# Zero-padding the 64-row keys and queries and the 65-column values of an attention to 128

### What is the reference?

```python
xn = _layernorm(x, ln1_g, ln1_b)
q = xn @ Wq                          # 16 heads of 64
k, v = jnp.split(xn @ Wkv, 2, axis=-1)   # 64 and 64
q = q.reshape(b, n, HEADS, DIM_HEAD).transpose(0, 2, 1, 3) * SCALE
sim = jnp.einsum('bhid,bjd->bhij', q, k)
attn = jax.nn.softmax(sim.astype(jnp.float32), axis=-1).astype(x.dtype)
out = jnp.einsum('bhij,bjd->bhid', attn, v)
out = out.transpose(0, 2, 1, 3).reshape(b, n, HEADS * DIM_HEAD)
return _layernorm(out @ Wo, ln2_g, ln2_b)
```

### What was edited?

The keys and the queries get 64 more partitions of zeros, so that the score matmul contracts 128 rows in place of 64. The values get 63 more columns of zeros per key chunk, so that the value matmul has 128 columns of weights and writes 128 partitions of pA. The zeros are written once by VectorE, ahead of everything that uses them. The tile ytA goes; sqs is used in its place. Everything else reads the same elements as before.

```diff
-                kT=sba("kT", [64, S], BF16),
-                vones=sba("vones", [128, KC * 65], BF16),
-                qhT=sba("qhT", [64, NH * 512], BF16),
+                kT=sba("kT", [128, S], BF16),
+                vones=sba("vones", [128, KC * 128], BF16),
+                qhT=sba("qhT", [128, NH * 512], BF16),
...
-                ytA=sba("ytA", [128, D], F32),
...
-        vset = E.v(lambda e: e.memset(A["vones"][:], 1.0), "VV")
+        vz = E.v(lambda e: e.memset(A["vones"][:], 0.0), "VV")
+        E.w("v", "VV", vz)
+        E.v(lambda e: e.memset(
+            A["vones"][:, :].rearrange("p (k c) -> p k c", c=128)[:, :, 64:65], 1.0))
+        E.v(lambda e: e.memset(A["kT"][64:128, :], 0.0))
+        vset = E.v(lambda e: e.memset(A["qhT"][64:128, :], 0.0), "VV")
+        st["pad_zero_vv"] = vset
...
-            out=A["vones"][:, kt * 65:kt * 65 + 64], in_=pA[2][:, 0:64]), "SS")
+            out=A["vones"][:, kt * 128:kt * 128 + 64], in_=pA[2][:, 0:64]), "SS")
...
-                A["kT"][0:64, kc * 128:(kc + 1) * 128],
-                A["qhT"][0:64, qoff:qoff + 512],
+                A["kT"][:, kc * 128:(kc + 1) * 128],
+                A["qhT"][:, qoff:qoff + 512],
...
-                pva[0:65, 0:512], A["vones"][:, kc * 65:kc * 65 + 65],
+                pva[:, 0:512], A["vones"][:, kc * 128:kc * 128 + 128],
...
+            E.w("t", "VV", st["pad_zero_vv"])
...
-        vy = E.v(lambda e, t=t: e.tensor_add(A["ytA"][:, 0:D], A["sqs"][:, 0:D],
+        vy = E.v(lambda e, t=t: e.tensor_add(A["sqs"][:, 0:D], A["sqs"][:, 0:D],
...
-        ln_tile(E, sh, A["ytA"][:, 0:D], resid[:, t * D:(t + 1) * D], i4 % 2,
+        ln_tile(E, sh, A["sqs"][:, 0:D], resid[:, t * D:(t + 1) * D], i4 % 2,
```

### What did one profiled run look like?

One profiled execution on the slowest core, in us unless ns is written; L12 is line 12 of the kernel. 1 busy time (PEld: TensorE's weight loads), 2 busy tenths in 40 slices (PEclk: granted clock), 3 DMA queues, 4 the chain that ended last, 5 costly groups with the idle time before them and its releaser, 6 DMA issues.

```text
span 8198.0 us, 67924 instructions; the slowest of 8 cores (8101.9 to 8198.0 us)
## 1 busy us (share of the span) xinstructions
PE 6248.3 (76%) x22235; PEld 2113.9 (26%) x22235; DVE 2516.9 (31%) x5339; ACT 2280.0 (28%) x3440; POOL 246.7 (3%) x428
## 2 busy tenths in 40 slices
PE   2399979969988996656621118898989898989896
PEld 2211211121111112222210013333433343334332
DVE  5401221121131112110134564343434343334334
ACT  1255345525534541101112112221212121212121
POOL 0000000000000000000001000000000000000000
PEclk9855555555555557778855559999999899899888
DMA  2100010010000003556530012233232223232322
GB/s 68 36 0 0 0 21 0 0 21 0 0 11 11 0 0 64 98 98 123 102 63 0 0 26 42 52 52 62 49 60 45 56 49 60 41 60 49 59 42 67
DMA packets 61633, 326.06 MB, mean 40 GB/s; under 512 B 7218, under 2 KB 7490, under 8 KB 46544
## 3 DMA queue, kind: packets, MB, share of 16 engines
q0 software_dynamic: 54400, 296.50, 20.3%
q1 hardware_dynamic: 6896, 25.23, 0.9%
HBM read 609.63 MB, written 8.39 MB: 75 GB/s over the span
## 4 chain that ended last, share of the span: by engine, by line
PE 70%; DVE 10%; DMA 8%; ACT 6%; issue 4%; POOL 1%; DVEq 0%; ACTq 0%; POOLq 0%; SPq 0%
PE pA L745 12%; PE pB L1486 12%; PE pB L723 11%; PE pA L1429 11%; PE pA L1436 5%; PE pB L1436 5%; DMA wgu<-guT 3%; DMA wobuf<-woT 3%; PE pB L832 3%; PE pB L1022 2%; PE pA L975 2%; ACT pTs L734 2%; PE pA L762 1%; DMA wibuf<-wiT 1%; PE pB L606 1%
## 5 line engine op out<-in xcount | busy, mean ns | idle before, releaser
L734 ACT ACTIVATE pTs<-pB,cbias 128x1024 bf16<-128x1024 f32 x1024 | 1133.7, 1113 | 1007.4 <-PE pB L723 1007.3
L1429 PE MATMUL pA<-x3T,wgu 128*128 128x512 bf16 x4096 | 1013.4, 392 | 239.4 <-DMA wgu<-guT 208.5
L745 PE MATMUL pA<-pTs,vones 128*65 128x512 bf16 x2048 | 1085.0, 633 | 69.3 <-ACT pTs L734 69.3
L723 PE MATMUL pB<-qhT,kT 64*128 64x512 bf16 x2048 | 1044.1, 618 | 0.5 <-ACT cbias L706 0.4
L1448 ACT ACTIVATE r7D<-pA,g7mb 128x512 f32<-128x512 f32 x512 | 351.8, 687 | 2406.8 <-PE pA L1436 1834.6
L1486 PE MATMUL pB<-dnTsb,actT 128*128 128x512 bf16 x4096 | 957.6, 395 | 72.0 <-DVE actT L1470 72.0
L758 DVE RECIPROCAL rrec<-pA 1x512 f32<-1x512 f32 x64 | 214.7, 3355 | 1749.5 <-PE pA L745 1749.5
L1429 PEld LDWEIGHTS pA<-x3T,wgu 128*128 128x128 bf16 x4096 | 383.8, 100 | 801.1 <-issue 487.8
L1458 DVE SCALAR_TENSOR_TENSOR t1D<-r7D,sgD 128x512 f32<-128x512 f32 x512 | 354.4, 692 | 765.6 <-ACT sgD L1453 765.6
L1486 PEld LDWEIGHTS pB<-dnTsb,actT 128*128 128x128 bf16 x4096 | 402.4, 101 | 619.7 <-issue 233.6
L1436 PE MATMUL pA<-x3T,wgu 128*128 128x512 bf16 x2048 | 506.8, 392 | 0.0
(11 more groups left out here) (229 smaller groups left out, 3722.8 us busy)
## 6 DMA issues: line engine op xcount, KB each, us to landing
wgu<-guT POOLq DMA_DIRECT2D x256, 512.0 KB, 5.1
wobuf<-woT POOLq DMA_DIRECT2D x64, 1024.0 KB, 10.1
wibuf<-wiT POOLq DMA_DIRECT2D x32, 1024.0 KB, 9.6
dnTsb<-dnT POOLq DMA_DIRECT2D x8, 4096.0 KB, 24.8
w<-w POOLq DMA_DIRECT2D x5, 2048.0 KB, 16.0
wbuf<-wq POOLq DMA_DIRECT2D x4, 2048.0 KB, 15.1
resid<-xb SPq DMA_DIRECT2D x4, 2048.0 KB
xst<-xb SPq DMA_DIRECT2D x16, 512.0 KB
```

The source lines that it names most:

```text
L723: r = E.t(lambda e, kc=kc, sub=sub, slot=slot, qoff=qoff: e.matmul(pB[slot][:, sub * 512:(sub + 1) * 512], A["kT"][0:64, kc * 128:(kc + 1) ...
L734: les[slot] = E.s(lambda e, slot=slot, pslot=pslot: e.activation(out=A["pTs"][:, pslot * 1024:(pslot + 1) * 1024], in_=pB[slot][:, 0:1024] ...
L745: r = E.t(lambda e, kc=kc, sub=sub, pslot=pslot, pva=pva: e.matmul(pva[0:65, 0:512], A["vones"][:, kc * 65:kc * 65 + 65], A["pTs"][:, pslo ...
L1429: E.t(lambda e, c8=c8, gid=gid, pg_ap=pg_ap, xoff=xoff: e.matmul(pg_ap, Dd["wgu"][gid % 2][:, c8 * 128:(c8 + 1) * 128], Dd["x3T"][:, c8 * ...
```

### How fast was the old version?

| | us |
|---|---|
| time before, median of 2 runs | 8420.42 (8279.33 to 8561.51) |
| the profiled execution's own time | 8199.58 |
| its span on the slowest core (core 4) | 8198.0 |
| TensorE matmuls, busy | 6248.3 (76%) |
| VectorE, busy | 2516.9 (31%) |
| ScalarE, busy | 2280.0 (28%) |

### Did it help?

Run time went down by 9.7%.

The changed kernel takes 7604.87 us in the median of 11 runs (7358.19 to 7934.24), the kernel before 8280.75 us in the median of 10 runs (8123.35 to 8561.51). The ratio is 0.9028 with a 95% interval of 0.8922 to 0.9133: it is faster by about 10%. That ratio leaves out executions in which the cores of a die were slowed by a lower clock, which the two medians contain, and so it is lower than the medians' own ratio. The profiled execution of the changed kernel took 7358.98 us.

The account below looks back on a forecast made before the run. TensorE at a low clock was taken to bound the attention, with ScalarE next. From about 8,240 us, saving 13 us x 64 heads = 840 us, less 40 us for clock and 10 us for zeroing, gave 7,450 us (7,300 to 7,720).

Parts of the forecast that it names:

- the clock, and not TensorE's idleness, was the limit: Attention: TensorE, busy 200.0 of 210 us at clock 0.50, sets the pace; the low clock doesn't come from idleness.
- the filled part of the array, rows and columns alike, holds the clock: Attention matmuls: addressed rows and columns, zero or not, set the clock; filling both makes a 512-column matmul add 0.22 us.
- The other leg: Expert stretch, granted 0.94: cited as evidence that the attention's low clock doesn't come from idleness.
- ScalarE would be the next limit: Attention: ScalarE's 1.113 us a pair of chunks becomes the limit; a head falls from 34.1 to 21 us.
- Handoffs: Attention, between engines: about 0.1 us for each pair of chunks within the 21 us head.
- The start of a head: Attention: the refill at the head's start, added with the epilogue's copy to ScalarE's 17.8 us a head.
- 16 exponentials: ScalarE's work in one attention head: 16 x 1.113 = 17.8 us.
- the four matmuls of a pair: TensorE's work for a pair of chunks in the attention at the high clock: 0.9 us.
- The deductions: Whole kernel: 40 us off the saving for a clock not full throughout, 10 us for zeroing.
- the Wo matmuls gain nothing: Wo matmuls after attention: they keep 64 rows and gain nothing, at 0.43 us each.
- The other side: Whole kernel: zeros don't count, matmuls keep their length, only zeroing is added; about 8,260 us, chance 0.09 within 2%.
- The starting point of 8,240 us: Whole kernel before the change: about 8,240 us, taken between the profiled execution and the faster timed run.

### Why was the prediction right, and where its step was off?

**What made it faster.** The score matmuls' contraction grew from 64 to 128 rows, and with it TensorE's granted clock in the attention went from 0.50 (1.2 GHz) to 0.99 (2.4 GHz). With the rows of the score matmuls padded alone the kernel took 7366.25 us; with the columns of the value matmuls padded alone it took 8108.35 us; with all layouts and zeroing kept but both matmuls narrow, 8150.67 us. The full change took 7358.98 us in its profiled execution. The zero rows count as rows: they add nothing to the result and release the clock all the same. TensorE's busy time per matmul in the attention fell from 0.50 us (528.75/1054) to 0.27 us (268.88/1014), and a head from 34.14 to 21.97 us.

**That the clock, and not TensorE's idleness, was the limit: right.** TensorE was busy 528.75 of 547 us in the first attention round at 0.50. The Trainium skill, "TensorE: Matmul & The Clock Gate", section "What's actually happening", says that the gate is set by how busy TensorE has been and that activity releases the throttle. Here the measurement decides against busy time alone: 97% busy at 64 rows stays low, and 78% busy (268.88 of 346 us) at 128 rows runs at 0.99.

**That the filled part of the array, rows and columns alike, holds the clock: wrong in half.** The prediction counted rows and columns of the addressed array. Only rows moved the clock: with the scores' rows padded alone it was 0.99, with the values' columns padded alone 0.50. In the stretches with Wo, where one kind of matmul runs with 128 columns throughout, 64 rows were granted 0.50 and 128 rows 0.88. For the forecast of the full change it made no difference, because it pads both, and that was luck. By this step padding only the scores and padding only the values had to come out alike, and they took 7366.25 and 8108.35 us. Still open is how rows are weighed in a mix: half of the matmuls (the values') had 128 rows before, and the attention ran low nonetheless.

**One piece of evidence was weaker than it looked.** The prediction read a clock of 0.83 at 39% busy, from 205 to 410 us of the kernel before, as proof that idleness doesn't hold the clock down. Up to about 320 us that stretch carries a printed clock of 1.00 that the matmuls contradict (shown in the last section). From 320 to 410 us TensorE was busy 41.33 of 90 us and was granted 0.60, still above the 0.50 of the attention at 97% busy, but not by much. The other leg, the expert stretch at 0.94 with matmuls of 128 rows, carries most of the argument.

**That ScalarE would be the next limit: right, and its size.** A head was put at 21 us and measured 21.97 us; the saving is 34.14 - 21.97 = 12.2 us a head in place of 13 us. Two terms were too small. Handoffs were put at 0.1 us a pair, 1.6 us a head; ScalarE waits 0.32 us seven times, 2.2 us, since the exponential's end starts value matmuls, then score matmuls, and only then the next exponential. The start of a head got about 1.0 us in the sum; it leaves ScalarE idle 1.32 us behind the last head's exponentials and 0.92 us behind the epilogue's copy, 2.2 us. One term was too large: 16 exponentials were put at 17.8 us by their listed mean, which overlaps, and keep ScalarE busy for 17.1 us (1094.7/64). TensorE was closer to being the limit than the forecast had it: the four matmuls of a pair were put at 0.9 us and take 1.01 us (2.43 - 0.41 = 2.02 us for two pairs), where ScalarE works 1.06 us. 64 x 12.2 = 779 us; the attention's end moved by 769.9 us.

**The deductions.** 40 us for a clock that isn't full throughout: in place of it each of the four rounds starts low for 3 to 9 us, seen as double-length matmuls up to 420, 932, 1,437 and 1,938 us, and the rest ran at the high level. 10 us for zeroing: nothing visible. VectorE's fills rose from one pass of 1.8 us to 3.5 + 0.1 + 3.5 + 6.9 us, yet the first head's reciprocal on the slowest core came at 445.6 us with the zeroing and narrow matmuls, and at 446.6 us without it.

**That the Wo matmuls gain nothing: right,** 0.43 us each before and after, at 0.50.

**The other side** (zeros don't count, about 8,260 us) didn't happen.

**How close 7,450 us came is in part luck.** The starting point of 8,240 us was 117 us above the fastest time of the kernel before (8123.35 us). From there the fastest of the changed kernel saved 765 us (7358.19 us), where 790 us were forecast: the gross saving of 840 us was 61 us above the 779 us of 64 measured heads, and the deductions of 50 us, for things that hardly happened, took most of that back. The start was 117 us too high and the saving 25 us too high, which leaves the 92 us between 7,450 and 7358.19 us.

**Weight loads were not the main cause.** The Trainium skill, "TensorE: Matmul & The Clock Gate", section "Weight-path perf modes — Fast Weight Load (FWL) and DoubleRow", says that the fast load applies when the number of weights is 128 and the type isn't FP32. The traces agree in direction: 65 columns took 146 ns and 128 columns 110 ns at 0.50. Padding the values' columns alone was worth 27.6 us over the attention at the low clock; that the quicker loads are the reason is likely and was not shown apart. At the high clock, where ScalarE is the limit, the same padding was worth nothing that can be seen: the last reciprocal starts at 2285.7 us with it and at 2286.8 us without.

### What carries over to other kernels?

Where a stretch has TensorE busy without gaps and its granted clock is 0.50, look at the contraction of its matmuls: here padding 64 rows to 128 with zeros cost nothing visible and brought TensorE's busy time per matmul from 0.50 to 0.27 us. Pad the rows first; in this kernel the columns brought nothing once the rows were full. Before pricing such a change, price the next engine in the chain: the matmuls nearly halved, but the head shrank only from 34.1 to 22.0 us, because ScalarE's exponentials and the handoffs between the two engines took over.

### What did the runs show of the hardware that was not expected?

In these runs the clock follows contracted rows and not the columns of weights: 0.99 with 128-row scores and 65-column values, 0.50 with 64-row scores and 128-column values. Zeros in those rows released it, with both operands zero there. In the Wo stretches with 128 rows the rows added were zero in the stationary operand throughout and in the moving one for half of the heads, and the clock rose too.

The granted clock of 1.00 that the profile prints for the first 320 us or so doesn't fit the matmuls there. The same four FP32 matmuls, here in the timeline of the kernel before and then of the changed kernel, take the same time:

```profile
3.86 3.75 PE L162 MATMUL pB<-stg,ones 1*128 1x512 f32 x4 [3.86 <-DMA stg<-lnv]
```

```profile
772.47 3.75 PE L162 MATMUL pB<-stg,ones 1*128 1x512 f32 x4 [1.11 <-DVE oaT L777]
```

The stretches around them say 1.00 (before) and 0.50 (after):

```profile
0.00:20.00 20.00, 7.49 (x8) 2.32 (x8) 2.46 (x5) 2.73 (x3) 2.35 (x10) 1.00 0.76 123
```

```profile
771.00:783.00 12.00, 7.85 (x9) 2.31 (x8) 0.68 (x1) 3.31 (x3) 0.00 (x0) 0.50 0.00 0
```

A matmul of this type and length does follow the clock: the two of a head's broadcast take 1.97 us in the kernel before, at 0.50, and 1.04 us in the changed kernel, at 0.99.

```profile
895.59 1.97 PE L762 MATMUL pA<-rrec,ones 1*64 1x512 f32 x2
```

```profile
703.51 1.04 PE L767 MATMUL pA<-rrec,ones 1*64 1x512 f32 x2 [0.50 <-DVE rrec L763]
```

So equal durations at 1.00 and 0.50 can't both be real. And at 312.7 us of the kernel before, still printed as 1.00, 16 bf16 matmuls of 512 columns take 6.39 us, 0.40 us each, where one adds 0.22 us at the high level. The likely reading, which wasn't tried, is that 1.00 is printed until the first change of clock is recorded. A granted clock is best checked against the duration of a matmul that also runs elsewhere.
